# First convolution stage of a deformable-convolution kernel: gathered corners weighed and summed by TensorE, three gathers in flight, loops written out

### What does this kernel compute?

```python
def _dcn_forward(x, offset_w, offset_b, dcn_w):
    ...
    v1 = pad_x[n_idx, y1i, x1i]
    v2 = pad_x[n_idx, y1i, x2i]
    v3 = pad_x[n_idx, y2i, x1i]
    v4 = pad_x[n_idx, y2i, x2i]
    ...
    value = (hh * hw * v1 + hh * lw * v2 + lh * hw * v3 + lh * lw * v4) * mask[..., None]
    out = jnp.einsum('nhwkc,ock->nohw', value, dcn_w.reshape(out_c, in_c, kk))
    return out
...
x = x + _L0_conv_ref(_gn(x), ...)
t = _to_tokens(x)
t = t + _L1_attn_ref(_ln_t(t), ...)        # the attention works on cosines of _ln_t(t)
t = t + _L1_ffn_ref(_ln_t(t), ...)
```

### What does the change do?

TensorE takes the gathered corners themselves as the stationary operand and a diagonal matrix, the identity scaled in each row by that pixel's weight, as the moving one; four such products for each tap, accumulated in PSUM, give the weighed sum, already transposed. VectorE builds the diagonal matrices of corners 0 to 2 of a tile in one operation (128 x 3456 elements), ScalarE those of corner 3 in nine. The copies of indices and weights to small buffers are gone, since the gathers read `r.idx` at constant places. GpSimd waits, before each gather, for the one issued three earlier, and before a tile's first for the transposes of the tile four earlier. PSUM holds two tiles of transposes and two rounds of outputs; TensorE turns tile n before it makes the products of tile n - 1. Every engine's loop is written out. `finish` computes the same as before and comes after the diagonals of a round's third tile. The diff, with most of the removed lines (they stand above) left out:

```diff
--- before.py
+++ after.py
@@ -334,34 +334,31 @@
     sb = lambda n, s, t=F32: stack.enter_context(nc.sbuf_tensor(n, s, t))
     sem = lambda n: stack.enter_context(nc.semaphore(n))
     W = 4
-    ROUNDS = 2 * LEAD // W
+    COUNT = 2 * LEAD
+    ROUNDS = COUNT // W
     GROUPS = ((0, 4), (4, 8), (8, 9))
     NG = len(GROUPS)
-    FINISH_STEPS = 45
-    ROUND_STEPS = 2 * W + FINISH_STEPS
...
+    IN_FLIGHT = 3
+    ON_DVE = 3
+    corners = [sb(f"cf_corners{j}", [P, TAPS, 4, P]) for j in range(W)]
+
+    diag = [sb(f"cf_diag{i}", [P, TAPS, 4, P]) for i in range(2)]
+    val_t = [sb(f"cf_val_t{i}", [P, TAPS * P]) for i in range(2)]
     xt, t1, xn, ph, tmp, tmp2, tmp3, q = (sb("cf_" + n, [P, W, P]) for n in ("xt", "t1", "xn", "ph", "tmp", "tmp2", "tmp3", "q"))
     cum, stat = sb("cf_cum", [P, W * HEADS, 2]), sb("cf_stat", [P, 12, W])
-    ps_t = [stack.enter_context(nc.psum_tensor(f"cf_ps_t{i}", [P, 512], F32)) for i in range(2)]
-    ps_y = stack.enter_context(nc.psum_tensor("cf_ps_y", [P, W * P], F32))
...
+    ps_t = [[stack.enter_context(nc.psum_tensor(f"cf_ps_t{i}_{g}", [P, 512], F32)) for g in range(NG)] for i in range(2)]
+    ps_y = [stack.enter_context(nc.psum_tensor(f"cf_ps_y{i}", [P, W * P], F32)) for i in range(2)]
+    dv, diag_dve, diag_act, tr_full, tr_free, prod_done, x_in, t1_ready, q_ready, stored = (
+        sem("cf_" + n) for n in ("dve", "diag_dve", "diag_act", "tr_full", "tr_free", "prod_done", "x_in", "t1_ready", "q_ready", "stored"))
+    gathered = [sem(f"cf_gathered{f}") for f in range(IN_FLIGHT)]
     PER_ROUND = (1 + W) * 16
     block = stack.enter_context(nc.Block())
 
...
     @block.gpsimd
     def _(pool):
-        def gather(i, j, at=None, ticks=(0,) * TAPS):
+        for n in range(COUNT):
+            i, j = divmod(n, W)
+            if n >= W:
+                pool.wait_ge(tr_full, (n - W + 1) * NG)
             for k in range(TAPS):
-                if k == 0:
-                    pool.wait_ge(idx_ready, i * W + j + 1)
...
+                col = n * TAPS + k
+                turn, f = divmod(col, IN_FLIGHT)
+                if turn:
+                    pool.wait_ge(gathered[f], turn * 16)
+                pool.indirect_dma_start(corners[j][:, k].rearrange("p c x -> p (c x)"), None, d.table,
+                                        bass.IndirectOffsetOnAxis(r.idx[:, col:col + 1], 0)).then_inc(gathered[f], 16)
 
     @block.vector
     def _(dve):
         v = nc.vector
-
-        def stage(tile, j):
...
+        st = Steps(dve, dv)
+
+        def scaled_ident(n):
+            if n >= 2:
+                dve.wait_ge(tr_full, (n - 1) * NG)
+            ident = r.ident[:].rearrange("p (o u x) -> p o u x", o=1, u=1).to_broadcast([P, TAPS, ON_DVE, P])
+            weights = r.wts[:, n, :, 0:ON_DVE].rearrange("p k (c o) -> p k c o", o=1).to_broadcast([P, TAPS, ON_DVE, P])
+            v.tensor_tensor(diag[n % 2][:, :, 0:ON_DVE, :], ident, weights, ALU.mult).then_inc(diag_dve, 1)
+
+        def finish(i):
             dve.wait_ge(prod_done, (i + 1) * W)
             dve.wait_ge(x_in, (i + 1) * 16)
-            dve.wait_ge(stored, i * PER_ROUND)
-            v.tensor_tensor(t1[:].rearrange("p t c -> p (t c)"), ps_y[:], xt[:].rearrange("p t c -> p (t c)"), ALU.add).then_inc(t1_ready, 1)
+            if i:
+                dve.wait_ge(stored, i * PER_ROUND)
+            v.tensor_tensor(t1[:].rearrange("p t c -> p (t c)"), ps_y[i % 2][:], xt[:].rearrange("p t c -> p (t c)"), ALU.add).then_inc(t1_ready, 1)
             dve.wait_ge(t1_ready, i + 1)
-            n0 = st.n
...
+        for n in range(COUNT):
+            i, j = divmod(n, W)
+            scaled_ident(n)
+            if j == 2 and i:
+                finish(i - 1)
+        finish(ROUNDS - 1)
 
     @block.scalar
     def _(act):
-        def corner(i, j):
-            n = i * W + j
...
+        def scaled_ident(n):
+            if n >= 2:
+                act.wait_ge(tr_full, (n - 1) * NG)
             for k in range(TAPS):
-                last = nc.scalar.activation(val[j % 2][0][:, k, :], corners[j][:, k, 0:P], ACT.Copy, scale=w_st[j][:, k, 0:1])
-            last.then_inc(act_val, 1)
...
+                for c in range(ON_DVE, 4):
+                    last = nc.scalar.activation(diag[n % 2][:, k, c, :], r.ident[:], ACT.Copy, scale=r.wts[:, n, k, c:c + 1])
+            last.then_inc(diag_act, 1)
+
+        for n in range(2):
+            scaled_ident(n)
+        for n in range(COUNT):
+            if n >= 2:
                 act.wait_ge(prod_done, n - 1)
-            else:
-                act.wait_ge(prod_done, i * W)
             for g, (g0, g1) in enumerate(GROUPS):
-                act.wait_ge(tr_full, (n + 2) * NG + g + 1)
-                nc.scalar.copy(val_t[j % 2][:, g0 * P:g1 * P], ps_t[(j * NG + g) % 2][:, 0:(g1 - g0) * P]).then_inc(tr_free, 1)
...
+                act.wait_ge(tr_full, n * NG + g + 1)
+                nc.scalar.copy(val_t[n % 2][:, g0 * P:g1 * P], ps_t[n % 2][g][:, 0:(g1 - g0) * P]).then_inc(tr_free, 1)
+            if n + 2 < COUNT:
+                scaled_ident(n + 2)
 
     @block.tensor
     def _(pe):
-        pe.sem_inc(tr_full, 2 * NG)
-        with pe.Fori(0, ROUNDS) as i:
...
+        def turned(n):
+            i, j = divmod(n, W)
+            pe.wait_ge(diag_dve, n + 1)
+            pe.wait_ge(diag_act, n + 1)
+            for landed in gathered:
+                pe.wait_ge(landed, (n + 1) * TAPS // IN_FLIGHT * 16)
+            for g, (g0, g1) in enumerate(GROUPS):
+                if n >= 2:
+                    pe.wait_ge(tr_free, (n - 2) * NG + g + 1)
+                for k in range(g0, g1):
+                    for c in range(4):
+                        last = nc.tensor.matmul(ps_t[n % 2][g][:, (k - g0) * P:(k - g0 + 1) * P], corners[j][:, k, c, :], diag[n % 2][:, k, c, :],
+                                                start=(c == 0), stop=(c == 3))
+                last.then_inc(tr_full, 1)
+
+        def product(n):
+            i, j = divmod(n, W)
+            pe.wait_ge(tr_free, (n + 1) * NG)
+            if j == 0 and i >= 2:
+                pe.wait_ge(t1_ready, i - 1)
+            for k in range(TAPS):
+                last = nc.tensor.matmul(ps_y[i % 2][:, j * P:(j + 1) * P], val_t[n % 2][:, k * P:(k + 1) * P], r.dcnw[:, k, :],
+                                        start=(k == 0), stop=(k == TAPS - 1))
+            last.then_inc(prod_done, 1)
+
+        for n in range(COUNT):
+            turned(n)
+            if n:
+                product(n - 1)
+        product(COUNT - 1)
 
 
 class ConvStep:
```

More of the change, by code:

```diff
@@ L362, in _ @@
     def _(sp):
-        with sp.Fori(0, ROUNDS) as i:
-            sp.wait_ge(t1_ready, i)
+        for i in range(ROUNDS):
+            if i:
+                sp.wait_ge(t1_ready, i)
             sp.dma_start(xt[:], token_tiles(d.x_tok, i, W)).then_inc(x_in, 16)
@@ L456, in _ @@
+        finish(ROUNDS - 1)
     @block.scalar
     def _(act):
-        def corner(i, j):
[L459 to L462, removed]
-            for k in range(TAPS):
-                last = nc.scalar.activation(val[j % 2][0][:, k, :], corners[j][:, k, 0:P], ACT.Copy, scale=w_st[j][:, k, 0:1])
-            last.then_inc(act_val, 1)
-        def copy_turned(i, j):
-            n = i * W + j
-            if j >= 2:
+        def scaled_ident(n):
+            if n >= 2:
+                act.wait_ge(tr_full, (n - 1) * NG)
+            for k in range(TAPS):
+                for c in range(ON_DVE, 4):
+                    last = nc.scalar.activation(diag[n % 2][:, k, c, :], r.ident[:], ACT.Copy, scale=r.wts[:, n, k, c:c + 1])
+            last.then_inc(diag_act, 1)
```

### Where does the old version spend its time?

One profiled execution on the slowest core, in us unless ns is written; L12 is line 12 of the kernel. 1 busy time (PEld: TensorE's weight loads), 2 busy tenths in 40 slices (PEclk: granted clock), 3 DMA queues, 4 the chain that ended last, 5 costly groups with the idle time before them and its releaser, 6 DMA issues. The chain is left out here.

```text
span 8970.8 us, 172356 instructions
## 1 busy us (share of the span) xinstructions
PE 7595.3 (85%) x59323; PEld 2167.8 (24%) x59323; DVE 3781.7 (42%) x14439; ACT 7673.2 (86%) x6204; POOL 1154.8 (13%) x1165
## 2 busy tenths in 40 slices
PE   4354989999999999999999999999988888888558
PEld 1343222222222222222222222222222121212134
DVE  4566333333334555454555454544533222224421
ACT  1222999999999999999999999999999999998541
POOL 0553111111111111111111111111000000000000
PEclk8676999999999999999999999999999999999775
DMA  6553111111111111111111111111100000000115
GB/s 211 165 150 99 49 48 50 47 49 48 49 48 49 51 50 50 48 52 52 51 50 50 49 52 45 50 53 51 31 11 7 8 8 8 7 8 13 52 49 176
DMA packets 514912, 491.53 MB, mean 55 GB/s; under 512 B 228057, under 2 KB 417177, under 8 KB 513570
## 3 DMA queue, kind: packets, MB, share of 16 engines
q0 software_dynamic: 92880, 304.42, 11.7%
q1 hardware_dynamic: 421202, 176.26, 7.5%
HBM read 398.77 MB, written 81.79 MB: 54 GB/s over the span
## 5 line engine op out<-in xcount | busy, mean ns | idle before, releaser
L921 ACT ACTIVATE e<-sc 128x1536 f32<-128x1536 f32 x5376 | 7281.0, 1678 | 182.8 <-PE sc L852 176.6
L871 PE MATMUL acc<-e,v_cur 128*9 128x512 f32 x32256 | 4333.9, 602 | 9.8 <-DVE acc_sb L803 9.8
L852 PE MATMUL sc<-b_unit,a_cur 32*128 32x512 f16 x16384 | 2184.2, 388 | 627.6 <-ACT e L921 567.8
L852 PEld LDWEIGHTS sc<-b_unit,a_cur 32*128 32x128 f16 x16384 | 538.7, 91 | 4560.6 <-ACT e L921 4148.9
L553 POOL DMA_INDIRECT corners<-table,idx_st x873 | 867.6, 994 | 4754.8 <-ACT e L921 4657.9
L871 PEld LDWEIGHTS acc<-e,v_cur 128*9 128x9 f32 x32256 | 485.9, 88 | 965.2 <-issue 953.8
L577 DVE SCALAR_TENSOR_TENSOR val<-corners,w_st,val 128x128 f32<-128x128 f32 x2619 | 711.5, 346 | 1.8
L803 DVE COPY acc_sb<-acc 128x512 f32<-128x512 f32 x129 | 89.2, 692 | 1371.5 <-PE acc L871 1350.4
L500 PE MATMUL cf_ps_t<-ident,cf_val 128*128 128x128 f32 x1152 | 172.9, 311 | 271.4 <-DVE cf_val L421 154.0
L475 ACT COPY cf_val_t<-cf_ps_t 128x512 f32<-128x512 f32 (+1 forms) x96 | 44.0, 479 | 404.1 <-PE cf_ps_t L500 266.8
L382 POOL DMA_INDIRECT cf_corners<-table,cf_idx x288 | 287.0, 997 | 473.3 <-DVE cf_idx L407 236.1
(11 more groups left out here) (326 smaller groups left out, 4854.9 us busy)
## 6 DMA issues: line engine op xcount, KB each, us to landing
table<-pix SPq DMA_DIRECT2D x16, 2304.0 KB, 18.4
ew<-in_ew SPq DMA_DIRECT2D x16, 1024.0 KB, 5.4
ew<-in_ew SPq DMA_DIRECT2D x64, 256.0 KB, 6.1
corners<-table,idx_st POOLq DMA_INDIRECT x873
x_ch<-in_x SPq DMA_DIRECT2D x4, 2048.0 KB, 10.8
qn<-q SPq DMA_DIRECT2D x64, 128.0 KB
ctx<-ctx_t SPq DMA_DIRECT2D x128, 64.0 KB, 1.8
out<-y SPq DMA_DIRECT2D x32, 256.0 KB, 2.0
```

Source lines behind the costliest of these rows:

```text
L852: last = self.nc.tensor.matmul(self.sc[k % self.SC][:, i, :], self.a[rows, t * P:(t + 1) * P], self.bst[u % 2][rows, :], start=True, stop= ...
L871: last = self.nc.tensor.matmul(self.acc[32 * h:32 * h + self.E1, :], self.v[:, t, h, :], self.e_of(j)[:, i, :], start=(t == 0), stop=(t == ...
L921: self.nc.scalar.activation(self.e_of(j)[:], self.sc[k % self.SC][:, 0:width, :], ACT.Exp, scale=1.0 / HD ** 0.5).then_inc(self.exp_done, 1)
```

### How fast was the old version?

| what | value |
|---|---|
| time, median of 3 | 8955.63 us |
| profiled execution: its time; its span in the profile | 8972.61 us; 8970.8 us |
| first gather of the stage starts | 236.59 us |
| stretch 376 to 446 us: PE, DVE, ACT, POOL busy | 34.40, 49.53, 18.47, 38.08 of 70 us |
| the same stretch: granted TensorE clock; share of the 16 DMA engines | 0.73; 0.54 |
| stretch 897 to 1121 us (the long stage): ACT busy; granted clock | 224.00 of 224 us; 1.00 |
| closing chain of VectorE in one round (`finish`) | from 405.61 to 425.50 us |
| DMA work of the gathers, 236 to 800 us | 75.52 MB, 46.4% of 16 engines |

### Faster or slower?

The kernel now needs 0.8% less time.

The kernel after takes 8871.68 us (median; 8861.69 to 8876.03), the kernel before, with one more run beside it, 8948.38 us. The ratio is 0.992, with a 95% interval of 0.9904 to 0.9936: 77 us less, about half of what was forecast, and just above the range.

A forecast was written before the change was run, and what follows sets the result against it. Gathers were taken to bound the first convolution stage, TensorE nearly full: 384 us plus 14 for the last tile and 15 for stalls, about 413 against 559; 8955.6 less 146 is 8810 us. Predicted 8815 us, range 8770 to 8870.

The forecast's parts named there:

- the sum: First convolution stage: 384 us of gathers, 14 us for the last tile, 15 us for stalls, about 413 against 559 us.
- The long stage behind starts later or earlier by just what this one gives: Stage behind the first convolution stage: only shifts in time, so the 146 us saved reach the kernel, 8955.6 to 8810 us.
- The stage itself: First convolution stage, first gather to last closing chain's start: about 413 us against 559, saving 146 us.
- the gathers' pace: GpSimd's gathers in the first convolution stage: 1.33 us each, 12.0 us a tile, 384 us in all.
- Its estimate of 3.8 us for that operation: VectorE's one large operation a tile in the first convolution stage: 3.8 us, from 0.69 us for 512 elements.
- TensorE's price: TensorE in the first convolution stage: 45 products a tile take 10.6 us at full clock, 340 us for 32 tiles.
- two dense rows: TensorE's records in the profile before: 18 products in 4.18 us and nine in 2.27 us, at full clock.
- The cap of three gathers in flight: Gathers landing 3.6 us after their start: three in flight allow one every 1.2 us at best, 1.33 taken.
- The rival in which landings take 4.5 us: Gathers landing in 4.5 us under load: stage some 460 us, kernel about 8860 us; no chance of its own given.
- The strongest way to slower: TensorE stays at the low clock: 21 us a tile, stage 690 us, kernel near 9085 us; chance of slower 0.05.

### Why was the prediction half right?

**The main cause of the measured gain was not in the sum at all.** It is that the stage's loops were written out. The kernel before with these loops written out, and the sampling as it was, took 8864.4 us (ratio 0.9902) against 8871.7 us (0.992) with the whole change. Writing out alone cut the stage from 559.1 to 520.2 us and the part behind it from 8175.1 to 8126.3 us. The weighing on TensorE, for which the forecast was made, added next to nothing as it stood: it left the stage at 513.9 us.

**"The long stage behind starts later or earlier by just what this one gives"** was the step that failed on that side. The part behind fell from 8169 and 8175 us (two profiles of before) to 8121.9 us, with the same text. Adding six one-column products to the kernel before, 24 instructions of TensorE at a place where it waits anyhow, brought this part to 8123.2 us and the kernel down by 45 us (8917.2 against 8962.1); 32 products brought it to 8100.4 us. So where TensorE's code lies decides this share. At a turn of the long stage's loop TensorE stood idle for 2.15 and 2.58 us before, and the granted clock was at its lower level behind it. In the whole long stage there were 18 such waits of over 1.5 us, 42 us together, and with the six products 7, 17 us; ScalarE's idle time fell from 183 to 130 us with them. The Trainium skill, in Runtime: NRT & Kernel Launch, section Instruction fetch mechanics, says that instructions come in blocks of 16 KiB and that a taken branch out of the blocks at hand waits for a fetch; by that the place within a block would matter. The trace agrees in the block's size (494 packets, 8.09 MB in the instruction queue of before) and in the time of the waits: each of the 18 ended 1.2 to 2.4 us after such a packet had landed. That the fetch is what TensorE waits for is thus likely; no run shows it by itself.

**The stage itself** was forecast at 413 us and took 513.9 us. The step that failed is the gathers' pace: 1.33 us each forecast, 1.73 us measured, 115 us over 288 gathers. Above the bare 1.25 us each (0.95 us and a gap of 0.30 us) stand 93 us of 32 gathers that VectorE's 3.76 us operation held up, each until 0.8 to 1.0 us after its end, and 40 us of longer gaps, mostly waits for the gather three earlier; the forecast had 23 us above it for both. With the operation cut into nine of 0.55 us, the gathers' busy time fell from 371 to 300 us. The prediction took VectorE off the path because its sum of busy time was small, and did not ask what one long operation does to the engine beside it. (Its estimate of 3.8 us for that operation was right, but does not follow from the row that it names: 0.69 us for 512 elements gives 4.7 us in proportion, so a fixed part of some 0.15 us was taken off unsaid.) The Trainium skill, in SBUF — State Buffer, section Who interferes with whom, says that a VectorE instruction with two SBUF inputs contends with a GpSimd instruction that reads SBUF, over a pair of ports that one of them locks for itself. This trace agrees, with 32 of 32. The same section infers that such an operation leaves the preparation of a DMA alone; for a gather, whose indices lie in SBUF, these 32 say otherwise.

**But the hold is not the price of the miss by itself.** Taking it away gave the stage only 28 us (nine operations) or 14 us (operation left out), since TensorE was hardly faster. The second step that failed is TensorE's price. It needed 480 us for the 32 tiles without the operation, 15 us a tile, where 10.6 us were forecast. With gathers for four tiles alone the same written-out code took 10.05 us a tile, 391 us with the waits for the closing chain. So 10.6 us was right for a TensorE without gathers beside it. While gathers run, its records come 0.7 us apart in stretches: 168 steps of 0.26 to 3 us, 144 us, against 10 steps and 6 us without them. The forecast took its price from two dense rows, though the same trace of the kernel before has such a stretch in every round (97 steps, 88 us in the stage). Two limits lay one behind the other, and the sum had neither. That the whole stage took 410.7 us with gathers for four tiles alone, close to the 413 us forecast, is chance: there TensorE set the pace, not the gathers from which the 413 us were added up.

**The cap of three gathers in flight** was sized right, as far as this shows: with nine in flight the stage fell by 7 us, and the kernel by 20 us, not clear of noise. The rival in which landings take 4.5 us had the stage at 460 us, and is not what happened: GpSimd's waits for an earlier gather were 47 us of 471, and most gathers followed the last by the usual 0.3 us. How long a landing took was not read from a trace.

**The strongest way to slower**, TensorE at the low clock throughout, did not come: the granted clock in the middle of the stage rose from 0.73 to 0.81 (376 to 446 us).

That the total landed within 57 us of the forecast is luck, owed to a second error: 101 us too little for the stage, against some 50 us of gain behind it that were not foreseen.

What stays open: by which way the gathers slow TensorE's steps (the loading of its code in blocks is not needed for it, for in the kernel before the steps came while none was loaded); why writing out gave the old sampling 38 us in the stage, of which the shorter unnamed waits of VectorE (4.1 against 27.2 us) and of TensorE (23 against 55 us) show a part; and what the weighing on TensorE does with the loops left in place, which was not run. With its large operation cut into nine the stage was 34 us shorter than with written-out loops alone (485.9 against 520.2 us), so the weighing may be worth something once it does not hold the gathers.

### What carries over to other kernels?

Before a gain is put down to the idea of a change, run its side part alone: here unrolling the loops gave all of it, and 24 instructions in an idle place gave about half of that. Where GpSimd issues indirect DMAs that bound a stage, keep VectorE's two-input operations short, for a gather can be held until the one running ends. Take an engine's price from a whole round and not from its densest rows. When two engines' chains are within some ten per cent of each other, price both under the load that they will share before taking the difference as gain.

### What did the runs show of the hardware?

- A two-input VectorE operation on SBUF holds an indirect DMA's preparation on GpSimd until 0.8 to 1.0 us after its end: 2.77 to 4.51 us instead of 0.94 us, once for each of 32 operations of 3.76 us. With nine operations of 0.55 us in its place 30 of these were gone; two gathers were held to 0.82 us after the last of 11 and of 15 operations without a gap (4.00 and 5.88 us).
- TensorE, at 45 products of 128x128 float32 a tile, runs in stretches in steps of 0.7 us and multiples while gathers of 256 KB start every 1.6 to 1.7 us; with none running the same code runs at 10.05 us a tile. In the kernel before such steps came in every round, in 480 us in which no block of TensorE's code was loaded.
- Shifting TensorE's code by 24 instructions changed the time of a kernel of 8962 us by 45 us, and by 128 instructions by 61 us, the computation being the same.
